# Two graph-attention layers on eight cores: adjacency loads of 1 MB read in place of 2 MB

## The edit

A load now holds two blocks, those of one step. The slots and the loading semaphores are 16 in place of 8, so buffer size and the bytes in flight are unchanged. GpSimd issues the loads at the same places in its program, in pairs where there was one, except that `load(0)` ahead of the first products carries half the bytes. The wait ahead of the final pass refers to the same step as before.

```diff
-JB = 4
+JB = 2
-ADJ_SLOTS, SIGN_SLOTS, PLUS_SLOTS, LOADS = 8, 6, 3, 8
+ADJ_SLOTS, SIGN_SLOTS, PLUS_SLOTS, LOADS = 16, 6, 3, 16
...
-            for n in range(1, 4):
+            for n in range(1, 8):
                 load(n)
             multiply_u(U_CUTS[0], U_CUTS[1])
-            load(4)
-            load(5)
+            for n in range(8, 12):
+                load(n)
...
-            loads_after = {1: (6,), 2: (7,), 3: (8, 9), 4: (10, 11), 5: (12, 13), 6: (14,),
-                           7: range(15, GROUPS * BATCHES)}
+            loads_after = {1: (12, 13), 2: (14, 15), 3: range(16, 20), 4: range(20, 24), 5: range(24, 28),
+                           6: (28, 29), 7: range(30, GROUPS * BATCHES)}
...
-                    act.wait_ge(masks_ready, last_step_of_batch(GROUPS * BATCHES - ADJ_SLOTS + 1) + 1)
+                    act.wait_ge(masks_ready, last_step_of_batch(GROUPS * BATCHES - ADJ_SLOTS + 3) + 1)
```

## The computation

```python
def _L0_gnn_ref(h, adj, a):
    wh1 = h @ a[:D, :]
    wh2 = h @ a[D:, :]
    e = wh1 + wh2.T
    e = jnp.where(e > 0, e, ALPHA * e)              # ALPHA = 0.2
    scores = jnp.where(adj > 0, e, MASK_VAL)
    attention = jax.nn.softmax(scores, axis=1)
    return jax.nn.relu(attention @ h)

def _L1_gnn_ref(x, adj_matrix, W, a):
    h = x @ W
    f1, f2 = h @ a[:F_OUT, 0], h @ a[F_OUT:, 0]
    e = jax.nn.leaky_relu(f1[:, None] + f2[None, :], NEG_SLOPE)   # 0.01
    e = jnp.where(adj_matrix > 0, e, MASK_FILL)
    attention = jax.nn.softmax(e, axis=1)
    return jax.nn.elu(attention @ h)

x = _layernorm(x + _L0_gnn_ref(x, adj, L0_gnn_a), axis=-1)        # x: 8192 x 64 f32
x = _layernorm(x + _L1_gnn_ref(x, adj, L1_gnn_W, L1_gnn_a), axis=-1)   # adj: 8192 x 8192 int32
```

## The kernel as it stood

| | |
|---|---|
| median of 3 runs | 917.98 us (917.07 to 921.82) |
| profiled execution | 920.35 us, span of the slowest core 918.5 us |
| spans of the cores | 908.6 to 918.5 us |
| busy: TensorE, ScalarE, VectorE, GpSimd | 79%, 70%, 66%, 13% |
| chain that ended last | DMA 59%, DVE 13%, PE 8%, ACT 7% |
| read from memory by this core | 276.96 MB, 302 GB/s over the span |
| adjacency load, issue to landing | 43.0 us median |

### Profiler output for the unedited kernel

One profiled execution on the slowest core, in us unless ns is written; L12 is line 12 of the kernel. 1 busy time (PEld: TensorE's weight loads), 2 busy tenths in 40 slices (PEclk: granted clock), 3 DMA queues, 4 the chain that ended last, 5 costly groups with the idle time before them and its releaser, 6 DMA issues.

```text
span 918.5 us, 21673 instructions; the slowest of 8 cores (908.6 to 918.5 us)
## 1 busy us (share of the span) xinstructions
PE 729.3 (79%) x9388; PEld 702.0 (76%) x9388; DVE 607.0 (66%) x1101; ACT 643.7 (70%) x637; POOL 115.7 (13%) x179
## 2 busy tenths in 40 slices
PE   1598678876576887998777888998777888998983
PEld 0498668776566777998777878998777788998973
DVE  4999546555445457794656457785656467885897
ACT  2777647765365676998767677997766777997740
POOL 3864300000000000010000000010000000010010
PEclk9799989999888999999999999999999999999997
DMA  7999999999999999999999999999999999999400
GB/s 120 76 85 86 102 104 81 97 83 58 61 67 115 94 86 97 87 93 88 91 94 92 89 87 101 88 93 88 98 87 94 87 87 87 88 92 87 44 1 12
DMA packets 23956, 77.31 MB, mean 84 GB/s; under 512 B 4862, under 2 KB 5046, under 8 KB 23734
## 3 DMA queue, kind: packets, MB, share of 16 engines
q0 software_dynamic: 18432, 67.12, 89.6%
q1 hardware_dynamic: 5206, 8.75, 4.1%
q10 hardware_dynamic: 224, 0.07, 0.1%
HBM read 276.96 MB, written 0.29 MB: 302 GB/s over the span
## 4 chain that ended last, share of the span: by engine, by line
DMA 59%; DVE 13%; PE 8%; ACT 7%; another core or an unknown queue 5%; issue 5%; POOL 1%; SPq 0%; DVEq 0%; POOLq 0%
DMA adj_sb<-adj_t 55%; PE acc L455 8%; ACT minus_sb L570 7%; DVE plus_sb L679 4%; DMA own_adj<-adj_t 3%; DVE minus_sb L672 2%; DMA adj_sb<-x_rows 2%; POOL stage L249 0%; DVE w_pair L957 0%; DVE plus L858 0%; DVE sum_part L973 0%; POOL plus L335 0%; DVE plus L701 0%; DVE stage L694 0%
## 5 line engine op out<-in xcount | busy, mean ns | idle before, releaser
L570 ACT ACTIVATE minus_sb<-u_rows,uv 128x1024 int8<-128x1024 f32 x512 | 555.4, 1140 | 180.4 <-PE acc L455 167.3
L455 PE MATMUL acc<-plus,plus_sb 128*128 128x195 bf16 x4480 | 442.3, 252 | 148.7 <-DVE plus_sb L679 146.3
L455 PEld LDWEIGHTS acc<-plus,plus_sb 128*128 128x128 fp8e4 x4480 | 386.2, 99 | 169.5 <-issue 163.2
L672 DVE TENSOR_TENSOR minus_sb<-minus_sb,adj_sb 128x1024 int16<-128x1024 int16 x224 | 153.9, 689 | 245.7 <-DMA adj_sb<-adj_t 236.6
L455 PE MATMUL acc<-minus,minus_sb 128*128 128x130 f16 x4544 | 315.6, 222 | 0.0
L455 PEld LDWEIGHTS acc<-minus,minus_sb 128*128 128x128 fp8e4 x4544 | 289.3, 99 | 0.6
L679 DVE TENSOR_TENSOR plus_sb<-adj_sb,minus_sb 128x1024 int16<-128x1024 int16 x224 | 153.0, 685 | 5.6 <-PE acc L455 5.6
L305 POOL DMA_DIRECT2D adj_sb<-adj_t x112 | 59.1, 529 | 669.0 <-DVE plus_sb L679 635.5
L672 DVE TENSOR_TENSOR minus_sb<-minus_sb,own_adj 128x1024 int16<-128x1024 int16 x60 | 43.7, 734 | 21.7 <-DMA own_adj<-adj_t 15.8
L570 ACT ACTIVATE minus_sb<-u_rows,other_uv 128x1024 int8<-128x1024 f32 x48 | 51.3, 1141 | 7.2 <-PE acc L455 7.0
L679 DVE TENSOR_TENSOR plus_sb<-own_adj,minus_sb 128x1024 int16<-128x1024 int16 x56 | 39.2, 700 | 3.9 <-PE acc L455 3.9
(11 more groups left out here) (168 smaller groups left out, 340.9 us busy)
## 6 DMA issues: line engine op xcount, KB each, us to landing
adj_sb<-adj_t POOLq DMA_DIRECT2D x112, 512.0 KB, 43.0
own_adj<-adj_t POOLq DMA_DIRECT2D x16, 512.0 KB, 28.7
u_rows<-u_dram SPq DMA_DIRECT2D x8, 512.0 KB, 14.0
x_res<-x_rows SPq DMA_DIRECT2D x8, 256.0 KB, 13.6
adj_sb<-x_rows SPq DMA_DIRECT2D x1, 1024.0 KB, 17.1
adj_sb<-x_rows SPq DMA_DIRECT2D x1, 768.0 KB, 11.0
adj_sb<-x_rows SPq DMA_DIRECT2D x1, 256.0 KB, 8.1
out<-stage SPq DMA_DIRECT2D x1, 256.0 KB, 3.0
```

Source lines behind the costliest of these rows:

```text
L455: ins = nc.tensor.matmul(acc[:, bank + b // per_bank, place:place + cols], masks[:, j, (block + b) * P:(block + b + 1) * P], parts[:, firs ...
L570: ins = nc.scalar.activation(minus_slot(t)[:, j, :], row, ACT.Sign, bias=v)
L672: tt(signs, signs, adjacency(t), ALU.bitwise_and).then_inc(minus_made, 1)
```

## Measured

Slower: a run takes 0.72% more time than it did.

| | before | after |
|---|---|---|
| median, same chip | 918.78 us (7 runs) | 924.91 us (7 runs) |
| profiled execution | 920.35 us | 928.17 us |
| slowest core's span | 918.5 us | 926.3 us |
| mean of the eight spans | 914.9 us | 921.3 us |

The ratio is 1.0072, with a 95% interval of 1.0053 to 1.0092: the changed kernel is slower by 0.7%, about 6.6 us (918.78 x 0.0072).

The account below looks back on a forecast made before the run. The prediction took the kernel to be bound by the adjacency loads, plus a tail of about 65 us. It summed 918 + 2 (packets) + 2 (start) - 2 (end) to about 920 us, range 908 to 940 us.

Parts of the forecast that it names:

- within 0.5%: Outcome case for the whole kernel: time within 0.5% of before, chance 0.38.
- slower: Outcome case for the whole kernel: slower than before by over 0.5%, chance 0.38.
- the packets: Adjacency loads: doubling the data packets, 16,384 to 32,768, adds 1 to 3 us, 2 us in the sum.
- the start: First load carries half the bytes, so the DMA may idle: up to about 3 us lost, 2 in the sum.
- the end: Last batch: the first step, with a load of its own, moves ahead, giving back 2 to 3 us.
- the packet time follows the bytes: Adjacency loads: something outside the packet count sets the rate, so the doubled count adds only 1 to 3 us.
- GpSimd off the path: Load issues rise from 128 to 256, some 68 us more on GpSimd, hidden in its 635.5 us of slot waits.
- The risk upward: Adjacency loads: a fixed packet cost, estimated 30 ns on 16,384 more packets, adds 31 us, about 948 us.
- The strongest way to a faster time: Finer loads bring masks earlier throughout, leaving TensorE less backlog behind the last load: about 911 us; faster by over 0.5%, 0.24.

## Review

### Why the prediction was right as to its range and wrong in its sum

The prediction was 920 us with a range of 908 to 940 us, and "within 0.5%" and "slower" as equally likely. The changed kernel took 924.91 us against 918.78 us, ratio 1.0072: inside the range, slower by over 0.5%. The range held because it left room for a cost per packet, and because 32 us is wide for a change of 6 us. The sum had three terms: the packets were put too low, the start was sized rightly, and the end gave back about half of what was said.

**The main cause is the number of data packets.** The change reads the same bytes in 32,768 packets of 2 KB written (8 KB read) in place of 16,384 of 4 KB (16 KB read). With these packets in the old slots and under the old waits the kernel took 1.0047 of its time before, and 1.0049 when read from the old layout: two thirds of the 0.72%. With twice the DMAs and completions but the old 4 KB packets it took 0.9995. With the old number of DMAs and 1 KB packets it took 1.0262, and with 2 KB packets 1.0111. So it is the data packets that cost, and not the number of DMAs, issues or completions. By the mean of the eight spans over all executions on one chip, the packets alone cost 4.6 us and the whole change 5.2 us. What the DMA engines needed shows it too. From 280 to 820 us, one window of 16 x 540 = 8,640 us of engine time, the queue's rows are, for the kernel before, the changed one, and the one with 1 KB packets:

```profile
q0 software_dynamic: 12087, 44.02, 97.5%
```

```profile
q0 software_dynamic: 24193, 44.05, 99.6%
```

```profile
q0 software_dynamic: 43415, 43.11, 103.1%
```

Divided by the data packets that the bytes make (44.02 MB in 4,096 bytes each are 10,747, and so on), a packet takes 0.784 us, 0.400 us and 0.212 us. With twice the DMAs and completions but the old packets it is 0.780 us, so the completions do not make the difference. The same 16 KB of reads thus hold an engine for 0.784, 0.800 and 0.846 us: almost proportional to the bytes, with 16 to 21 ns more for each further packet. As packets overlap (the DMA share stands over 1.00), the kernel's time grows by less: 24.0 us x 16 engines / 49,152 packets is 8 ns.

The Trainium skill, in DMA: Bandwidth & Descriptors, "Why small descriptors are slow (HBM only)", tells of a fixed overhead for each packet on the engine's internal bus, and of 32 bytes of descriptor for each operation. The runs agree that a packet has a fixed part, 16 to 21 ns here; whether it is one of these two they do not show. It still counts between 8 and 16 KB of reads, as a half per cent of a kernel whose DMA engines are full for nearly its whole span.

**The step that failed: "the packet time follows the bytes", with 1 to 3 us for the doubled count.** The mechanism, a kernel bound by its loads, was right, and so was it that the packet time is almost that of the bytes. The term was mis-sized: the doubled packets alone cost 4.3 us (914.66 x 0.0047) issued as two loads, and 10.2 us (914.66 x 0.0111) issued as one. The argument for it was weak: one stretch runs at 64 GB/s and another at 92 with the same packets, so something besides the count sets the rate. These rates are those of all queues; the loads alone ran at 63 GB/s (5.04 MB in 80 us) and 82 GB/s (44.02 MB in 540 us). So the argument holds as far as it goes, but it doesn't show that the count sets none of the rate.

**The start: up to 3 us lost as the first load carries half the bytes, 2 us in the sum. It came.** From 0 to 20 us the loads wrote 0.37 MB in place of 0.60 MB (means over the eight cores), and 0.42 MB in the second execution of the changed kernel; in the five other kernels that were run, whose first slot is filled whole, it was 0.58 to 0.68 MB. At 60 us it is 0.22 and 0.18 MB behind, which at the 81.6 GB/s of the loads in the long stretch is 2.7 and 2.2 us. TensorE does not feel it in the first pass, whose sums are ready at 131.1 us before and 131.4 us after. How much of it reaches the end is not settled. At 820 us the changed kernel is 0.33 MB behind. As 0.22 MB of this is from the start, these two executions alone could not say what the packets cost; that rests on the runs with the new packets in the old slots.

**The end: 2 to 3 us given back, as the first step of the last batch has a load of its own. About half of it came.** The prediction took the landing just ahead of 853.5 us for the last one. The last load of the kernel before was issued at 824.49 us and landed at 863.2 us; the other was two loads earlier, and the tail behind the last landing is 55 us and not 65 us. In the changed kernel the last two loads land 2.45 us apart, so that the first step does move ahead. But the chain hangs on the last step, and what is saved there is only the masks of the step before it: from the last landing to the end it is 54.9 us before and 53.7 and 53.5 us after, 1.2 to 1.4 us less. Against this the last landing is 7.6 us later, which leaves the 6.4 us by which the mean of the eight spans grew.

**What stays open.** The changed kernel's slowest core stood 0.25% (2.3 us) above that of the kernel with the same packets in old slots, in the same rounds, with intervals that overlap (1.0049 to 1.0099 against 1.0028 to 1.0071). The means of their eight spans lie 0.7 us apart. So the finer slots, with what they lose at the start and give back at the end, cost little or nothing in the mean; the rest, a wider spread of the cores, is not explained.

**GpSimd off the path: right.** Its issues of streamed loads took 118.9 us in place of 59.1 us and it still waited 584.1 us for slots; with twice the issues and the old packets the time did not move (0.9995).

**The risk upward, 30 ns for each packet and 948 us.** It was the right mechanism, too large in size. The 5,206 packets of the hardware queue were not all small: they carried 8.75 MB, so that their mean of 116 ns is in part the time of bytes. Where that queue moved only 0.02 MB, from 200 to 280 us of the kernel before, its 1,043 packets took 1.7% of 16 x 80 us, 21 ns each. The 30 ns were a guess. Measured are 16 to 21 ns of engine time for a further data packet, and 4 to 10 ns if the time that the kernel lost is multiplied by 16 engines and divided by the added packets.

**The strongest way to a faster time, masks earlier all along and less backlog.** It did not come: VectorE's wait for the streamed loads went from 236.6 us in 80 waits to 245.4 us in 141. The engines that bring the data were full in both kernels, and the finer grain cut the waits into smaller ones and took none away.

### What to carry to other kernels

Where the DMA engines are full for nearly the whole span, halving a load gives back only the work of one step behind the last landing, here 1.2 us, and a first load of half the size leaves the engines idle at the start, here for 2 to 3 us. Count besides what the halving does to the packets. If a load must be made smaller there, cut it so that the contiguous run of a partition stays whole: two DMAs of 64 partitions with 4 KB packets cost nothing, two of 128 partitions with 2 KB packets cost 0.5%. A rate that changes from stretch to stretch is no proof that packets are free; the test is the same bytes in twice and four times the packets. Compare the bytes of the one queue, too: the GB/s of a window count all of them, and 1 MB of another queue that moves from one window to the next looks like a faster and a slower stretch.

### What the runs showed of the hardware that was not expected

- Packets of 2 KB cost more in one DMA of 256 packets (1.0111, 1.0067 to 1.0154) than in two of 128 (1.0047, 1.0029 to 1.0065), on the same chip. The means of the eight spans are 917.0 us over 4 executions and 913.9 us over 10. From 280 to 820 us the loads moved nearly the same (43.87 and 43.98 MB on the slowest cores). Why one DMA is dearer is open.
- GpSimd's issue takes 0.53 us for a DMA of 128 packets, 0.715 us for one of 256 and 0.742 us for one of 512: it follows neither the packets nor the bytes. Two DMAs of 64 packets each take 0.524 us each, twice as long in sum as one of 128.
- The stretch from about 200 to 280 us is slow for the adjacency loads in every run: 4.83 to 5.14 MB in 80 us as means over the cores, 60 to 64 GB/s, against 80 to 82 GB/s in the long stretch. A packet of 4 KB holds an engine for 1.04 us there in the kernel before (99.9% of 1,280 us for 5.04 MB), and for 0.784 us later. No run here tells what sets it.
